# Cross attention's residual: from a TensorE product to a VectorE addition, with a new order of issue

### Which function is being tuned?

```python
def fp4_quant_dequant(x):                      # blocks of 16 along the last axis
    scale = jnp.maximum(jnp.max(jnp.abs(xb), axis=-1, keepdims=True) / 6.0, 1e-12)
    idx = jnp.searchsorted(_MID, jnp.abs(xb / scale))
    return (_GRID[idx] * jnp.sign(xb / scale) * scale).reshape(shape)

x = x + self_attention(_layernorm(x), ...)     # causal, q and k with rope, k and v from a latent
x = x + cross_attention(_layernorm(x), ctx_768, ...)   # softmax(q k^T / 8) v, then @ Wo + bo
gate = fp4_linear(h, w_gate)                   # h = _layernorm(x)
y = fp4_linear(h, w_up)
x = x + fp4_linear(silu(gate) * y, w_down)
```

### What was edited?

For each row tile the third product of `xo` is gone, and with it the matrix `centred`; `vwo` loses its gaps and is 129 columns wide in place of 137. The copy of `xo` out of PSUM by ScalarE is gone. VectorE does in its place, for each row tile, one operation that takes the product out of PSUM, adds x1 and subtracts its mean (`mv2`), and writes `x2` in the layout with gaps; one small operation for the group writes the column of means. The gaps of `x2` are filled once by GpSimd. `x1` and `mv2` now stay in use until `x2` is made. All tables of ticks are new. Most of them are left out below: the ones shown are of the steps around the change and of the filling products.

```diff
--- before.py
+++ after.py
@@ -38,6 +38,7 @@
 GUARDED = BLK + 1
 XW = XB * GUARDED + 1
 MEAN = XW - 1
+VW = DM + 1
 MX_BANK, PV_BANK = 4, 7
...
-          "x1": [340, 569, 861, 923, 1185, 1268, 1353, 1398, 1510, 1518],
-          "x1T": [363, 580, 876, 931, 1204, 1275, 1367, 1405, 1520, 1529],
-          "sim": [368, 616, 887, 936, 1211, 1281, 1381, 1421, 1526, 1537],
-          "xprobT": [481, 711, 966, 1000, 1305, 1331, 1442, 1482, 1567, 1576],
-          "xo": [487, 716, 973, 1010, 1309, 1337, 1450, 1486, 1568, 1580],
-          "x2": [496, 724, 983, 1019, 1315, 1342, 1457, 1493, 1574, 1589],
-          "maxx": [519, 735, 997, 1026, 1318, 1345, 1459, 1498, 1577, 1594],
...
+          "x1": [364, 568, 850, 903, 1153, 1233, 1315, 1386, 1515, 1521],
+          "x1T": [372, 584, 860, 911, 1169, 1244, 1370, 1427, 1522, 1535],
+          "sim": [378, 605, 864, 928, 1185, 1248, 1390, 1431, 1527, 1539],
+          "xprobT": [455, 699, 924, 990, 1280, 1327, 1447, 1478, 1572, 1583],
+          "xo": [461, 705, 961, 995, 1293, 1333, 1450, 1484, 1574, 1588],
+          "x2": [470, 712, 966, 1007, 1304, 1342, 1457, 1489, 1579, 1596],
+          "maxx": [484, 716, 976, 1014, 1326, 1347, 1462, 1497, 1582, 1599],
...
-             "hold": [8, 10, 11, 12, 14, 16, 19, 21, 24, 138, 139, 173, 216, 241, 254, 280, 282, 283, 311, 313, 315, 317,
-                      319, 331, 361, 378, 381, 392, 394, 435, 480, 543, 552, 681, 752, 778, 781, 988, 990, 1021, 1024, 1031,
-                      1094, 1332, 1501, 1517, 1547, 1549, 1559, 1588, 1593, 1601, 1618, 1622, 1654, 1657, 1658, 1660, 1666,
-                      1668, 1674, 1676, 1681, 1694, 1697],
...
-END = 1701
+             "hold": [9, 12, 14, 19, 21, 38, 39, 42, 45, 47, 49, 168, 173, 177, 187, 210, 212, 215, 275, 277, 279, 303, 311,
+                      314, 318, 320, 323, 345, 354, 398, 407, 409, 410, 416, 418, 428, 491, 498, 506, 508, 630, 647, 649,
+                      715, 717, 723, 783, 787, 859, 910, 1060, 1074, 1077, 1303, 1434, 1440, 1490, 1495, 1551, 1554, 1601,
+                      1604, 1607, 1609, 1611, 1619, 1621, 1638, 1663, 1672, 1674, 1681, 1682, 1684, 1686, 1689, 1690, 1691,
+                      1694, 1695, 1699, 1712, 1715],
...
+END = 1719
...
 NSLOT = len(SLOTS)
@@ -376,7 +379,7 @@
         xwo = early([P, XI // P, DM])
         vraw = early([P, 2, B, DM])
         wqk = sb("wqk", [P, XH, B, XK])
-        vwo = sb("vwo", [P, 2, B, XW])
+        vwo = sb("vwo", [P, 2, B, VW])
         vsum = sb("vsum", [P, 2, B])
         vneg = sb("vneg", [P, 2, B])
         wscale = sb("wscale", [P, WALL // BLK])
@@ -385,7 +388,6 @@
         wdT = sb("wdT", [P, 3, DM])
         ident = sb("ident", [P, P])
         centre = sb("centre", [P, P])
-        centred = sb("centred", [P, XW])
         identb = sb("identb", [P, P], bf16)
         causal = sb("causal", [P, S], bf16)
         summed = sb("summed", [P, 2, S], bf16)
@@ -439,7 +441,7 @@
         xden = sb("xden", [P, R, XH])
         xrden = sb("xrden", [P, R, XH])
         xprobT = late([P, R, 2 * P])
-        x2 = late([P, RX, XW])
+        x2 = sb("x2", [P, RX, XW])
         sums3 = sb("sums3", [P, R])
         var3 = sb("var3", [P, R])
         rstd3 = sb("rstd3", [P, R])
@@ -456,7 +458,7 @@
         maxh = sb("maxh", [P, R, FFB])
         reciph = sb("reciph", [P, R, FFB])
         dqhT = late([P, R, 3 * P])
-        outr = sb("outr", [P, NT, DM])
+        outr = late([P, NT, DM])
 
         st2 = pb("st2", 1024)
         stp = [st2[:, 0:512], st2[:, 512:1024]]
@@ -827,8 +829,7 @@
                 for half in range(2):
                     if step == f"vneg{half}":
                         pool.wait_ge(s["vsum_d"], half + 1)
-                        pool.wait_ge(s["guards_ready"], 1)
-                        g.tensor_scalar(vwo[:, half, :, MEAN], vsum[:, half, :], 1.0 / DM, None, ALU.mult)
+                        g.tensor_scalar(vwo[:, half, :, VW - 1], vsum[:, half, :], 1.0 / DM, None, ALU.mult)
                         g.tensor_scalar(vneg[:, half, :], vsum[:, half, :], -1.0 / DM, None, ALU.mult)\
                             .then_inc(s["vneg_d"], 1)
 
@@ -837,12 +838,7 @@
                 if step == "cross":
                     g.memset((kx, vx)[i][:, :, :, :], 0.0).then_inc(s["cross_ready"], 1)
                 if step == "guards" and i == 0:
-                    g.memset(centred[:, 0:MEAN], 0.0)
-                    g.memset(centred[:, MEAN:XW], 1.0 / DM)
-                    g.memset(vwo[:, :, :, :], 6.0 * TINY * EPS ** 0.5 / XH).then_inc(s["guards_ready"], 1)
-                    pool.wait_ge(s["guards_ready"], 1)
-                    pool.wait_ge(s["centre_ready"], 1)
-                    g.tensor_copy(guarded(centred)[:, :, 0:BLK], blocks(centre[:, :])).then_inc(s["guards_ready"], 1)
+                    g.memset(x2[:, :, :], 6.0 * TINY * EPS ** 0.5).then_inc(s["guards_ready"], 1)
                 if step == "guards" and i == 1:
                     g.memset(hid[:, :, :, :], 6.0 * TINY)
                     g.memset(tanh[:, :, :], 0.0).then_inc(s["hidden_ready"], 1)
@@ -1010,8 +1006,8 @@
 
                 act.wait_ge(s["vneg_d"], half + 1)
                 for b in range(B):
-                    last = nc.scalar.activation(guarded(vwo[:, half, b, :])[:, :, 0:BLK], blocks(vraw[:, half, b, :]),
-                                                ACT.Identity, bias=vneg[:, half, b:b + 1])
+                    last = nc.scalar.activation(vwo[:, half, b, 0:DM], vraw[:, half, b, :], ACT.Identity,
+                                                bias=vneg[:, half, b:b + 1])
                 last.then_inc(s["vwo_d"], 1)
 
             def exp_unit(n, u):
@@ -1051,7 +1047,7 @@
                     copy(flat(attT[:, r, :]), banks[bank_of(k, 0)][:, 0:count * P]).then_inc(s["attT_d"], 1)
                 if step == "x1T":
                     act.wait_ge(s["x1T_mm"], n + 1)
-                    wait(act, "xo_mm", before)
+                    wait(act, "sim_mm", before)
                     copy(flat(x1T[:, r, :]), banks[bank_of(k, 0)][:, 0:count * P]).then_inc(s["x1T_d"], 1)
                 if step == "xexp":
                     act.wait_ge(s["xsh_d"], n + 1)
@@ -1063,10 +1059,6 @@
                     act.wait_ge(s["xprobT_mm"], n + 1)
                     wait(act, "xo_mm", before)
                     copy(flat(xprobT[:, r, :]), banks[bank_of(k, 0)][:, 0:2 * count * P]).then_inc(s["xprobT_d"], 1)
-                if step == "x2":
-                    act.wait_ge(s["xo_mm"], n + 1)
-                    wait(act, "outr_d", end - RX + 1)
-                    copy(flat(x2[:, rx, :]), banks[bank_of(k, 0)][:, 0:count * XW]).then_inc(s["x2_d"], 1)
                 if step == "sums3":
                     wait(act, "x2_d", n + 1)
                     wait(act, "var3_d", before)
@@ -1336,6 +1328,7 @@
                 if step == "x1":
                     dve.wait_ge(s["o_mm"], n + 1)
                     wait(dve, "x1T_mm", before)
+                    wait(dve, "x2_d", before)
                     wait(dve, "stats2_d", before)
                     v.tensor_tensor(flat(x1[:, r, :]), banks[bank_of(k, 0)][:, 0:count * DM],
                                     flat(xin[:, k // NT, k % NT:k % NT + count, :]), ALU.add).then_inc(s["x1_d"], 1)
@@ -1362,6 +1356,18 @@
                     dve.wait_ge(s["xden_d"], n + 1)
                     wait(dve, "xprob_d", before)
                     v.reciprocal(flat(xrden[:, r, :]), flat(xden[:, r, :])).then_inc(s["xrden_d"], 1)
+                if step == "x2":
+                    dve.wait_ge(s["xo_mm"], n + 1)
+                    dve.wait_ge(s["mv2_d"], n + 1)
+                    if k == 0:
+                        dve.wait_ge(s["guards_ready"], 1)
+                    wait(dve, "outr_d", end - RX + 1)
+                    m = banks[bank_of(k, 0)][:, 0:count * VW].rearrange("p (r c) -> p r c", c=VW)
+                    for i in range(count):
+                        own = r.start + i
+                        v.scalar_tensor_tensor(guarded(x2[:, rx.start + i, :])[:, :, 0:BLK], blocks(x1[:, own, :]),
+                                               mv2[:, own, 0:1], blocks(m[:, i, 0:DM]), ALU.subtract, ALU.add)
+                    v.tensor_tensor(x2[:, rx, MEAN], m[:, :, DM], mv2[:, r, 0], ALU.add).then_inc(s["x2_d"], 1)
                 if step == "maxx":
                     dve.wait_ge(s["x2_d"], n + 1)
                     wait(dve, "scalex_d", before)
@@ -1719,14 +1725,11 @@
                     last.then_inc(s["xprobT_mm"], 1)
                 if step == "xo":
                     pe.wait_ge(s["xprobT_d"], n + 1)
-                    if k == 0:
-                        pe.wait_ge(s["guards_ready"], 2)
                     m = claim(bank_of(k, 0), "x2_d", n + 1)
                     for i, x in enumerate(own):
-                        dst = m[:, i * XW:(i + 1) * XW]
+                        dst = m[:, i * VW:(i + 1) * VW]
                         for c in range(2):
```

(187 more changed lines are left out.)

57 lines of the change are left out of this document (removed), and 92 rows, old and new, of tables (ROW_AT, SLOT_AT).

### Where does the old version spend its time?

One profiled execution on the slowest core, in us unless ns is written; L12 is line 12 of the kernel. 1 busy time (PEld: TensorE's weight loads), 2 busy tenths in 40 slices (PEclk: granted clock), 3 DMA queues, 4 the chain that ended last, 5 costly groups with the idle time before them and its releaser, 6 DMA issues.

```text
span 282.6 us, 7123 instructions
## 1 busy us (share of the span) xinstructions
PE 252.8 (89%) x2087; PEld 131.5 (47%) x2087; DVE 234.4 (83%) x906; ACT 195.6 (69%) x427; POOL 190.6 (67%) x366
## 2 busy tenths in 40 slices
PE   3968898899896998989899999899999999988986
PEld 2534564443342643435335455433465554565444
DVE  2599797898988599999989999999999545887782
ACT  5467669977588586587667595876667888854532
POOL 8999846765447643588554645687676477898882
PEclk9999999999999599999999999999999999999999
DMA  6813700209630782000357000000000000000001
GB/s 190 236 54 128 203 10 1 101 16 238 98 117 1 201 161 92 3 9 22 103 105 125 12 10 5 1 4 2 3 10 23 12 0 2 0 10 13 1 19 37
DMA packets 20157, 16.80 MB, mean 59 GB/s; under 512 B 1896, under 2 KB 19544, under 8 KB 20120
## 3 DMA queue, kind: packets, MB, share of 16 engines
q1 hardware_dynamic: 19592, 15.77, 22.2%
q10 hardware_dynamic: 528, 0.59, 0.8%
HBM read 8.83 MB, written 7.34 MB: 57 GB/s over the span
## 4 chain that ended last, share of the span: by engine, by line
PE 38%; DVE 18%; POOL 16%; issue 14%; ACT 9%; DMA 3%; SPq 1%; POOLq 0%; DVEq 0%; ACTq 0%
DVE summed L1284 8%; PE pvp L1660 6%; PE st L1645 5%; PE mxp L1616 4%; PE misc L1728 2%; PE misc L1743 2%; PE misc L1758 2%; ACT probs L1025 2%; PE misc L1746 2%; DMA qs<-nrows 2%; POOL rstd L754 2%; PE misc L1709 2%; DVE rmax L1284 1%; ACT turned L891 1%; POOL probs L862 1%
## 5 line engine op out<-in xcount | busy, mean ns | idle before, releaser
L1284 DVE CUSTOM_DVE_ANT_0 summed<-mxp,causal 128x256 bf16<-128x256 f32 (+3 forms) x256 | 112.4, 483 | 8.4 <-PE mxp L1616 7.8
L1025 ACT ACTIVATE probs<-st 128x1024 f32<-128x1024 f32 (+2 forms) x96 | 84.1, 876 | 20.4 <-PE st L1645 18.8
L763 POOL TENSOR_SCALAR_AFFINE_SELECT probs<-probs 128x256 f32<-128x256 f32 x128 | 49.4, 417 | 29.9 <-ACT probs L1025 29.7
L1660 PE MATMUL pvp<-probs,va 128*32 128x256 f32 (+3 forms) x640 | 46.5, 388 | 0.5 <-POOL probs L763 0.5
L1616 PE MATMUL mxp<-ks,qs 48*128 48x256 bf16 (+3 forms) x256 | 34.6, 305 | 5.9 <-DVE rmax L1284 3.6
L891 ACT ACTIVATE space<-misc 128x256 f32<-128x256 f32 (+7 forms) x61 | 26.3, 434 | 17.2 <-PE misc L1729 7.6
L1645 PE MATMUL st<-qs,ks 50*128 50x256 bf16 (+3 forms) x320 | 34.5, 276 | 3.6 <-ACT probs L1025 2.0
L1616 PEld LDWEIGHTS mxp<-ks,qs 48*128 48x128 bf16 x256 | 11.3, 94 | 30.4 <-issue 13.7
L1660 PEld LDWEIGHTS pvp<-probs,va 128*32 128x32 f32 x640 | 15.2, 108 | 18.3 <-issue 10.7
L1645 PEld LDWEIGHTS st<-qs,ks 50*128 50x128 bf16 x320 | 11.6, 94 | 25.5 <-issue 10.9
L561 POOL TENSOR_TENSOR tanh<-tanh,space 128x352 f32<-128x352 f32 x16 | 13.3, 835 | 14.0 <-DVE tanh L1173 13.9
(11 more groups left out here) (252 smaller groups left out, 539.7 us busy)
## 6 DMA issues: line engine op xcount, KB each, us to landing
parts_dram<-parts SPq DMA_DIRECT2D x8, 384.0 KB, 2.6
qs<-parts_dram SPq DMA_DIRECT2D x14, 192.0 KB, 4.1
ks<-parts_dram SPq DMA_DIRECT2D x14, 192.0 KB, 5.6
parts_dram<-parts SPq DMA_DIRECT2D x8, 256.0 KB, 3.0
xin<-in_x SPq DMA_DIRECT2D x4, 256.0 KB, 3.1
parts_dram<-parts SPq DMA_DIRECT2D x8, 128.0 KB, 3.1
out<-outr SPq DMA_DIRECT2D x16, 64.0 KB, 1.6
qs<-nrows SPq DMA_DIRECT2D x32, 2.0 KB
```

Source lines behind the costliest of these rows:

```text
L763: last = g.affine_select(out=m, in_=m, compare_op=ALU.is_ge, fill=0.0, base=0, pattern=[[0, 2], [1, P]], channel_multiplier=-1)
L1025: nc.scalar.activation(probs[n % 2][:, 2 * pair:2 * pair + 2, at:at + w], st2[:, :].rearrange("p (h q) -> p h q", h=2)[:, :, 0:w], ACT.Exp ...
L1284: last = v.tensor_tensor_reduce(out=summed[:, u % 2, e * w:(e + 1) * w], in0=mxp[u % 3][:, e * w:(e + 1) * w], in1=causal[:, S - w:S], sca ...
L1660: last = mm(pvp[32 * i:32 * i + 32, q0:q0 + w], va[b % 2][:, j, GH * g + i, :], probs[n % 2][:, i, at:at + w], start=(j == 0 and n % SHARE ...
```

### How long did it take before?

| | |
|---|---|
| median of 3 runs | 283.45 us (281.9 to 285.46) |
| profiled execution, its own time | 284.32 us |
| profiled execution, span | 282.6 us |
| mean granted TensorE clock | 0.988 |
| TensorE products | 252.8 us busy, 89% of the span |
| VectorE | 234.4 us, 83% |
| ScalarE | 195.6 us, 69% |
| GpSimd | 190.6 us, 67% |
| the chain that ended last | PE 38%, DVE 18%, POOL 16%, issue 14%, ACT 9%, DMA 3% |

### What happened to the run time?

Change in run time: +1.2%.

The kernel after takes 288.22 us in the median of 20 runs (284.65 to 289.78); the kernel before, beside it, 283.81 us (281.5 to 286.25). The ratio is 1.0119, with a 95% interval of 1.0079 to 1.0159: slower, by less than 2%. The ratio leaves out the executions that lie over 1.5% above the fastest of their kernel, eight of the kernel after (above 289 us) and one of the kernel before (286.25 us), and the medians of all would give 1.0155. The 20 times of the kernel after come in three groups: six at 284.7 to 285.0, six at 287.6 to 288.6 and eight at 289.2 to 289.8 us. The profiled execution was one of the first group, 284.65 us with a span of 282.9 us.

The account below looks back on a forecast made before the run. No single engine bounds throughout: VectorE is nearly full from 100 to 135 and 170 to 205 us, TensorE from 205 to 240. +2.5 - 2 - 2 gave about 1.5 us less than 283.45: 282.0 us predicted, range 275.5 to 288.0.

Parts of the forecast that it names:

- The engines' sums: Whole kernel: VectorE's busy time rises from 234 to about 241 us, still below TensorE at about 246.
- The cost and relief of the new work: VectorE's new operations cost 2.5 us where it is full; TensorE's dropped products give back 2 us in the last 80 us.
- The balance by the new order: New order can move attention's maxima towards the stretch from 205 us on, balancing VectorE and TensorE: 2 us gained.
- The strongest way to the other side: VectorE's queue grows between 100 and 205 us, attention slots slip, new order opens gaps: 290 us; no chance of its own.
- the case given most chance: Whole kernel: a time within 2% of the kernel before, chance 0.58.

### Why was the prediction wrong: the start of the new order was not in the sum?

**The main cause.** The kernel became slower through its new order of issue, and what two small edits at the start of that order gave back is more than the loss; the new arithmetic did not cause it. With the new order and the old arithmetic the kernel took 289.04 us, 1.0226 times the kernel before; with the new arithmetic and the old order it took 283.67 us, 1.003 times, an interval that holds 1. Attention's first maximum started at 31.95 us before and at 39.83 or 43.37 us after, in a short and in a long execution (284.65 and 289.56 us). In the new order GpSimd builds a matrix for 3 us ahead of the projection's first deviation, and TensorE has five filling products in place of nine around that time. Moving the matrix back by one number took the kernel from 289.61 to 285.72 us, and five more filling products then to 281.23 us, 0.9938 times the kernel before (on another chip, where that took 283.33 us). Neither edit touched the arithmetic or the time of any step behind tick 22 of 1719. The first of them alone does not beat the short executions of the kernel after (285.33 to 286.95 us against 284.65 to 284.95); both together do (280.12 to 281.95).

**The engines' sums: right for VectorE, a little off for TensorE.** The prediction put VectorE at about 241 us and TensorE at about 246; the profile after has 241.1 and 247.5. VectorE's new operation was priced at 0.34 us after a similar one and measured 0.33; the small one was estimated at 0.15, from no row, and measured 0.154.

**The cost and relief of the new work, +2.5 and -2 us: their sum is borne out.** Near zero was forecast, and in the old order the ratio is 1.003 (0.9986 to 1.0075), with 239.8 us of VectorE for 234.4. In the new order the old and the new arithmetic gave 1.0226 and 1.0223 on one chip, no difference either. Neither term was measured by itself.

**The balance by the new order, -2 us: this is the step that failed.** The prediction gave the order only a gain, by attention's maxima moved to where VectorE had room; the order alone came out at +2.3%, not -0.7%. It did what was meant: VectorE is busy for 30.48 us from 205 to 240 us, 24.57 before (29.27 with the order alone), and in the profiled execution the last exponential of attention starts at 238.62 us in place of 244.03. But it pays at both ends. It pays 7.9 us and more ahead of the first maximum, and 5.7 us behind the last exponential: from there to the end it is 44.3 us in the kernel after, 38.6 in the kernel before, and 44.3 again in every other profile with the new order. Both are in part exchange for the 13.3 us by which the stretch between them became shorter: the second batch's rows are turned from 25.70 us on, ahead of the first maximum, where they were turned from 32.49 us on, behind it, and even with both edits the maxima start 3.3 us later than in the kernel before (35.23 us). That the start has time to give back is shown by the two edits; what the longer end costs was not tried. In the profiled pair, a short execution after beside one before, the three shifts nearly cancel (284.65 and 284.32 us); the kernel's longer executions, of 287.6 us and more, make the median 288.22.

The prediction read the rows from 100 to 240 us and gave the first 30 us no term. The first 14 us were the place to look: VectorE is busy for 5.23 of them before and TensorE for 8.74, and the first scaled rows, which much else waits for, need three small operations on GpSimd, which is busy for 12.81. How much of a shift at the start reaches the end differs. With first maxima at 35.23, 37.28, 39.83 and 40.48 us in four kernels of the new order the spans were 278.4, 280.4, 282.9 and 283.6 us, 243.1 or 243.2 us more in all four. In three other profiles of the new order it was 244.4 to 245.9 us, and in the old order 2.05 us of delay at the first maximum were 0.9 us at the end.

**What the delay is made of.** First, the scaled rows come at 12.83 us and not at 9.82, behind GpSimd's twelve selects. The same change of one number took the kernel before from 283.33 to 285.06 us, a ratio of 1.0103 (1.0031 to 1.0176). Second, TensorE sits idle for 5.1 us and then works slowly; here the kernel after, then the kernel before, with equal numbers of products of the same shapes:

```profile
14.25 1.09 PE L1482 MATMUL st<-ident,xn 128*128 128x128 f32 x4 [5.10 <-ACT xn L890]
16.92 2.98 PE L1521 MATMUL mxp<-xnT,wq 128*128 128x512 f32 x4
```

```profile
11.32 0.60 PE L1476 MATMUL st<-ident,xn 128*128 128x128 f32 x4
13.48 1.88 PE L1515 MATMUL mxp<-xnT,wq 128*128 128x512 f32 x4
```

The lengths lie near two to one, 1.09 to 0.60 us for the four turnings and 3.62 (in the long execution) to 1.88 us for the four larger products: TensorE's lower and its higher level. With filling products up to the arrival of the rows the same four products took 1.89 us. The Trainium skill, in "TensorE: Matmul & The Clock Gate", Part 1, says that the clock is 1.2 GHz by default and that activity releases it to 2.4 GHz; the trace agrees, by the lengths of the products (1.89 us behind filling products, 2.98 us behind idle time). Third, in a long execution, a VectorE operation of 0.18 us took 4.07 us while GpSimd ran four fills back to back. Moving that operation away in the kernel after, and nothing else, left it at 288.38 us (1.0194), with another collision in its profile, so this alone explains little of the loss. With the matrix later, moving it away brought 285.72 us to 284.16 (ratios 1.0101 and 1.003, whose intervals overlap), and filling instead brought 281.23 us.

**The strongest way to the other side, 290 us: near in time, wrong in its main mechanism.** It had VectorE's queue grow between 100 and 205 us and attention slip behind it. With just that work added in the old order the kernel lost nothing that could be measured. Its other half, that the new order opens gaps, was right, but the costly gap is TensorE's 5.1 us at the start, and filling products did not cover it.

**The range.** It ended at 288.0 us and the median is 288.22. A start that differs between executions (39.83 and 43.37 us in two profiles of one kernel) goes with times of the kernel after from 284.65 to 289.78 us. That the ratio stayed within 2%, the case given most chance, does not bear out the sum, which had the wrong sign. With both edits the kernel was 2.1 us faster than the one before (281.23 and 283.33 us), near the 1.5 us forecast; as the filling products are in that number, it does not show that the balance term was sized right.

These things stay open. The parts of the pace and of the collision in the 4.5 us that filling brought are separated only by kernels that were not run side by side (284.16 and 281.23 us, with 282.83 and 283.33 us for the kernel before beside them). What makes an execution long is not settled. The kernel after with more filling products alone, its matrix still early, was not tried, nor were more of them in the kernel before, nor another order of the last 44 us; and no profile of the middle group of its times was taken.

### What carries over to other kernels?

When a change brings a new order of issue, compare the first microseconds of both orders engine by engine before anything else: what the first product of real data waits for is a term of the sum, and much of it can reach the end (2.9 us at the first maximum went with 3.9 us of the median here; in the old order 2.05 us went with 1.7). Look at the stretch behind the last large operation in the same way: here it grew by 5.7 us. Work that nobody needs yet (a fill, a constant matrix) belongs behind the first small operations that others wait for, even on an engine that is far from full. Where a matrix engine has to wait at the start, products that nobody reads are worth their place up to the moment the data comes.

### What did the runs show of the hardware that was not expected?

The granted clock in the rows of 14 to 28 us reads 1.00 in both profiles of the kernel after, while four products there took 2.98 and 3.62 us in place of 1.88; the length of a known product told the pace, and that column did not. In the kernel before with its matrix built early the column read 0.78 in the same stretch, with 3.45 us for the four products.

A VectorE operation with one SBUF input and 70 columns waited for GpSimd. It was under way from 24.61 to 28.68 us, and GpSimd's four fills from 24.35 to 28.63 us: it came free when all four were done, not the first. An addition of two SBUF inputs took 2.38 us in place of 0.69 beside one GpSimd operation of 2.09 us that reads two. Beside a GpSimd fill, which reads nothing, the same addition took 0.69 us (in the kernel before at 21.03 us, the fill from 20.56 to 21.90 us). The Trainium skill, in "SBUF — State Buffer", section "Who interferes with whom", calls the port pair shared by the two an exclusive lock that the later one waits for, names `tensor_scalar` among the operations of VectorE that can take it, and says that one with two SBUF inputs contends only with a GpSimd instruction that reads SBUF. The trace agrees on all three (the operation of 4.07 us is a `TENSOR_SCALAR` that began behind the first fill; the addition waited beside a product of two SBUF inputs and not beside a fill), and the wait of 4.07 us spanned four instructions in a row.
